# One router product for four batches on column groups of the array, and the softmax bias of layer one moved from VectorE to GpSimd

### What does this kernel compute?

```python
# layer one attention: q, k, v from the normed x and context
scores = where(mask == 0, -1e9, einsum('btd,bsd->bts', q, k) * scale)
cross = einsum('bts,bsd->btd', softmax(scores), v)        # then norm, gate, added to x
# layer one experts: each token goes to 1 of 8
scores_aE = x_aD @ router_DE                              # (1792, 256) @ (256, 8)
vals, idx = top_k(scores_aE, 1)
# layer two: attention without mask, then
logits = einsum('bsd,de->bse', x, Wr) * SCALE             # each token goes to 2 of 8
_, idx = top_k(logits + rb, 2)
```

### What was edited?

The router's weights of both layers are put side by side in one 128 x 32 block per half of the features (16 columns of weights, 16 of zeros). The product is turned round: the weights are the stationary side, and the 112 tokens of a batch move. Four batches are done together in every fourth step, each on 32 columns of the array, so that the result is 128 rows (4 batches x 32) by 112 tokens. ScalarE copies it to memory, TensorE turns it with one transpose after that of the probabilities, and ScalarE reads the 8 columns of each of the four batches. In layer one's attention GpSimd does the two small operations behind the row maximum, in the middle of its root computation.

```diff
@@ -214,7 +214,7 @@
         gates_raw, tanh_g = f.take(4), f.take(4)
-        route_w = [f.take(KD, E), f.take(KD, E)]
+        route_w = f.take(KD, P // GT)
         rb_bc = f.take(E)
@@ -267,6 +267,7 @@
             a.xn = ar.take(2, D)
+            a.logitsT = ar.take(T)
             k = Arena((KT, 0, 1792))
@@ -469,6 +474,12 @@
+        def turned_logits(b):
+
+            if b < NB - 1:
+                return ps[0:T, 5, SJ * T:SJ * T + P]
+            return ps[0:T, 3, 264 + T:264 + T + P]
+
         def load_expert(eng, l, e4, s):
@@ -788,10 +799,9 @@
                     b = i - 5
-                    if has(b):
-                        act.wait_ge(a.router_done.sem, a.router_done.at(b + 1))
-                        nc.scalar.activation(tile_of(logits, b), ps[0:T, 3, 264:264 + E], ACT.Copy,
-                                             scale=1.0 if l.n == 0 else SCALE).then_inc(a.logits_ready.sem, 1)
+                    if has(b) and b % GT == GT - 1:
+                        act.wait_ge(a.router_done.sem, a.router_done.at(b // GT + 1))
+                        nc.scalar.copy(a.logitsT, ps[:, 3, 264:264 + T]).then_inc(a.logitsT_ready.sem, 1)
                     b, v = i + 2, (u + 2) % 4
@@ -805,6 +815,12 @@
                         ins.then_inc(a.q_ready.sem, 1)
+                    b = i - 5
+                    if has(b) and b % GT == GT - 1:
+                        act.wait_ge(a.logits_turned.sem, a.logits_turned.at(b // GT + 1))
+                        turned = turned_logits(b).rearrange("p (b c) -> p b c", b=GT)
+                        nc.scalar.activation(logits[0:T, b + 1 - GT:b + 1], turned[:, :, l.n * E:(l.n + 1) * E], ACT.Copy,
+                                             scale=1.0 if l.n == 0 else SCALE).then_inc(a.logits_ready.sem, 1)
                 loop(body)
@@ -1096,13 +1112,16 @@
-                    if isinstance(i, int) and due(upto(b, NB)):
-                        pe.wait_ge(a.logits_ready.sem, a.logits_ready.at(upto(b, NB)))
-                    if has(b):
+                    if has(b) and b % GT == GT - 1:
                         pe.wait_ge(a.xnT_ready.sem, a.xnT_ready.at(b + 1))
+                        if due(b // GT):
+                            pe.wait_ge(a.logits_ready.sem, a.logits_ready.at(b // GT))
+                        w = P // GT
                         for k in range(KD):
-                            ins = mm(ps[0:T, 3, 264:264 + E], xnT[:, k, b * T:(b + 1) * T], route_w[l.n][:, k], start=(k == 0),
-                                     stop=(k == KD - 1))
+                            for j in range(GT):
+                                ins = mm(ps[j * w:(j + 1) * w, 3, 264:264 + T], route_w[:, k],
+                                         xnT[:, k, (b + 1 - GT + j) * T:(b + 2 - GT + j) * T], start=(k == 0),
+                                         stop=(k == KD - 1))
                         ins.then_inc(a.router_done.sem, 1)
@@ -1133,10 +1152,16 @@
                             pe.wait_ge(a.pT_ready.sem, a.pT_ready.at(b))
+                        if due(upto(b - 5, NB) // GT):
+                            pe.wait_ge(a.logits_ready.sem, a.logits_ready.at((b - 5) // GT))
                         for j in range(SJ):
                             ins = nc.tensor.transpose(ps[0:SR, 5, j * T:(j + 1) * T],
                                                       a.probs[0:T, j * SR:(j + 1) * SR], ident[0:T, 0:T])
                         ins.then_inc(a.pT_done.sem, 1)
+                    b = i - 5
+                    if has(b) and b % GT == GT - 1:
+                        pe.wait_ge(a.logitsT_ready.sem, a.logitsT_ready.at(b // GT + 1))
+                        nc.tensor.transpose(turned_logits(b), a.logitsT, ident).then_inc(a.logits_turned.sem, 1)
                 loop(body)
@@ -1493,17 +1518,13 @@
                                 dve.wait_ge(a.pT_done.sem, a.pT_done.at(b))
+                                dve.wait_ge(a.max_ready.sem, a.max_ready.at(b))
                             dve.nop(nofuse=True)
                             v_.tensor_tensor_reduce(a.probs[0:T], ps[0:T, 4, 0:S], a.mask_add[0:T, v % 2],
-                                                    1.0, -BIG, ALU.add, ALU.max, smax[0:T]).then_inc(own.sem, own.one())
+                                                    1.0, -BIG, ALU.add, ALU.max, smax[0:T]).then_inc(a.smax_ready.sem, 1)
                     newton(1)
-                    if has(b) and l.n == 0:
-                        dve.wait_ge(own.sem, own.total())
-
-                        v_.scalar_tensor_tensor(smax[0:T], smax[0:T], cq[0:T, v:v + 1], cq[0:T, v:v + 1],
-                                                ALU.add, ALU.subtract).then_inc(own.sem, own.one())
                     newton(2)
-                    if has(b):
+                    if has(b) and l.n == 1:
                         dve.wait_ge(own.sem, own.total())
@@ -2019,6 +2040,8 @@
                              channel_multiplier=-1).then_inc(ident_ready, 1)
+            pool.wait_ge(ident_ready, 5)
+            g_.memset(route_w, 0.0).then_inc(ident_ready, 1)
@@ -2028,14 +2051,26 @@
             pool.dma_start(a.vbias, bv.partition_broadcast(P)).then_inc(small_in, 16)
+            pool.wait_ge(ident_ready, 6)
             for n in range(2):
-                pool.dma_start(route_w[n], router_w[n].rearrange("(k p) e -> p k e", p=P)).then_inc(small_in, 16)
+                pool.dma_start(route_w[:, :, n * E:(n + 1) * E], router_w[n].rearrange("(k p) e -> p k e", p=P)).then_inc(small_in, 16)
             pool.dma_start(rb_bc, rb.partition_broadcast(P)).then_inc(small_in, 16)
             pool.dma_start(b1_c, w1_b.rearrange("(k p) -> p k", p=P), allow_slow_non_contiguous=True
                            ).then_inc(small_in, 16)
             def attention(l):
                 a = A[l.n]
+
+                def bias(b):
+
+                    if not has(b):
+                        return
+                    v = b % 4
+                    pool.wait_ge(a.smax_ready.sem, a.smax_ready.at(b + 1))
+                    g_.tensor_scalar(smax[0:T], smax[0:T], cq[0:T, v:v + 1], cq[0:T, v:v + 1], ALU.add, ALU.subtract
+                                     ).then_inc(a.bias_own.sem, 1)
+                    pool.wait_ge(a.bias_own.sem, a.bias_own.at(b + 1))
+                    g_.tensor_scalar(nbias[0:T, v:v + 1], smax[0:T], -SCALE, None, ALU.mult).then_inc(a.max_ready.sem, 1)
@@ -2053,6 +2088,7 @@
                             ins.then_inc(own.sem, own.one())
+                            bias(i)
                             pool.wait_ge(own.sem, own.total())
```

More of the change, by code:

```diff
@@ L295, in flamingo @@
                 a.mask_sum = one_layer("a", "mask_sum", l)
+                a.smax_ready = one_layer("a", "smax_ready", l)
+                a.bias_own = one_layer("a", "bias_own", l)
                 a.mask_stored = one_layer("a", "mask_stored", l)
@@ L323, in flamingo @@
             a.xnturn_done = both_layers("a_xnturn_done", l, NB)
-            a.router_done = both_layers("a_router_done", l, NB)
-            a.logits_ready = both_layers("a_logits_ready", l, NB)
+            a.router_done = both_layers("a_router_done", l, NB // GT)
+            a.logitsT_ready = both_layers("a_logitsT_ready", l, NB // GT)
+            a.logits_turned = both_layers("a_logits_turned", l, NB // GT)
+            a.logits_ready = both_layers("a_logits_ready", l, NB // GT)
             a.xnT_ready = both_layers("a_xnT_ready", l, NB)
@@ L497, in attention_left @@
             eng.wait_ge(a.final_read.sem, a.final_read.at(NB))
-            eng.wait_ge(a.logits_ready.sem, a.logits_ready.at(NB))
+            eng.wait_ge(a.logits_ready.sem, a.logits_ready.at(NB // GT))
             eng.wait_ge(a.xnT_ready.sem, a.xnT_ready.at(NB))
@@ L1234, in shared @@
                     back(l, 0, c)
-                pe.wait_ge(a.logits_ready.sem, a.logits_ready.at(NB))
+                pe.wait_ge(a.logits_ready.sem, a.logits_ready.at(NB // GT))
                 pe.wait_ge(a.xnT_ready.sem, a.xnT_ready.at(NB))
```

### What did one profiled run look like?

The page is one execution under the profiler, slowest core; times in us unless marked ns, Lnnn a source line. Parts: engine busy times, 40 slices in busy tenths (PEclk is TensorE's granted clock), DMA queues, the critical chain, the costliest instruction groups (busy, mean ns, idle before and its releaser), DMA issues.

```text
span 794.8 us, 17816 instructions
## 1 busy us (share of the span) xinstructions
PE 767.0 (97%) x5566; PEld 488.6 (61%) x5566; DVE 512.0 (64%) x1543; ACT 371.4 (47%) x753; POOL 203.8 (26%) x371
## 2 busy tenths in 40 slices
PE   7999999999999999999999999999899999999986
PEld 6788887656655555555678888765534444444444
DVE  4689876472265555553376666659667877787747
ACT  2778875331121221221154555533257777777730
POOL 5433333411112222211011011023213344333310
PEclk9899999999999999999999999999999999999999
DMA  7577678300400010111375673400001111111117
GB/s 195 130 215 211 192 197 308 126 0 0 131 21 28 27 42 27 31 32 32 113 216 163 212 249 116 158 24 1 26 15 49 42 42 48 49 42 42 41 50 250
DMA packets 50774, 77.38 MB, mean 97 GB/s; under 512 B 7830, under 2 KB 33948, under 8 KB 50684
## 3 DMA queue, kind: packets, MB, share of 16 engines
q1 hardware_dynamic: 25936, 37.91, 16.4%
q10 hardware_dynamic: 19612, 24.92, 9.8%
q0 software_dynamic: 5136, 13.41, 5.7%
HBM read 64.39 MB, written 11.83 MB: 96 GB/s over the span
## 4 chain that ended last, share of the span: by engine, by line
PE 80%; DVE 7%; issue 2%; DMA 2%; ACT 1%; POOL 1%; SPq 1%; DVEq 0%; ACTq 0%; POOLq 0%
PE ps L1345 25%; PE ps L1375 12%; PE ps L1197 7%; PE ps L1227 7%; PE ps L1087 4%; PE ps L1387 4%; PE ps L1034 4%; PE ps L1078 3%; PE ps L1157 3%; PE ps L1124 3%; PE ps L1118 2%; PE ps L1065 2%; PE ps L1291 1%; PE ps L1137 1%; PE ps L1104 1%
## 5 line engine op out<-in xcount | busy, mean ns | idle before, releaser
L2136 POOL DMA_INDIRECT returned<-work,ints x48 | 58.3, 1215 | 236.9 <-DVE work L1944 153.7
L1345 PE MATMUL ps<-expert_weights,work 128*32 x720 | 109.0, 595 | 1.6 <-issue 0.7
L1345 PE MATMUL ps<-work 128*32 128x512 f32 x240 | 108.6, 595 | 0.0
L1375 PE MATMUL ps<-expert_weights,work 128*32 (+1 forms) x456 | 106.3, 379 | 2.0 <-ACT xn_turned L896 2.0
L1904 DVE COPY expert_weights<-expert_weights 128x1024 f32 x120 | 81.0, 693 | 41.7 <-PE ps L1345 35.3
L1375 PE MATMUL ps<-work 128*32 128x256 f32 (+1 forms) x624 | 90.9, 379 | 0.0
L1345 PE MATMUL ps<-expert_weights,layer_constants 128*64 x288 | 89.0, 462 | 0.4 <-issue 0.4
L1375 PEld LDWEIGHTS ps<-expert_weights,work 128*32 128x32 f32 (+1 forms) x456 | 55.8, 123 | 53.3 <-issue 25.0
L932 ACT COPY work<-ps 128x512 f32<-128x512 f32 x48 | 28.2, 587 | 115.4 <-PE ps L1387 115.4
L1375 PE MATMUL ps<-xn_turned,work 128*32 128x256 f32 (+1 forms) x312 | 75.2, 379 | 0.0
L1345 PE MATMUL ps<-xn_turned,layer_constants 128*64 128x352 f32 x216 | 73.6, 463 | 0.0
(11 more groups left out here) (341 smaller groups left out, 1740.5 us busy)
## 6 DMA issues: line engine op xcount, KB each, us to landing
expert_weights<-in_L_ffn_W_dram ACTq DMA_DIRECT2D x24, 512.0 KB, 6.1
work<-in_ctx_dram SPq DMA_DIRECT2D x32, 336.0 KB
expert_weights<-in_L_ffn_w_eDF_dram ACTq DMA_DIRECT2D x8, 704.0 KB, 5.2
expert_weights<-in_L_ffn_w_eDF_dram SPq DMA_DIRECT2D x8, 704.0 KB, 9.4
xn_rows<-expert_weights ACTq DMA_DIRECT2D x32, 112.0 KB, 3.5
work<-returned SPq DMA_DIRECT2D x16, 224.0 KB, 4.6
expert_weights<-mask_rows SPq DMA_DIRECT2D x16, 164.1 KB, 4.3
expert_weights<-in_L_ffn_w_eFD_dram ACTq DMA_DIRECT2D x4, 640.0 KB, 9.3
```

The costliest lines, as they stand in the source:

```text
L1345: ins = mm(ps[lo:hi, 2 * half + h, 0:l.FH], m.gT[:, u % 2, k, lo:hi], w, start=(k == 0), stop=(k == KD - 1))
L1375: ins = mm(ps[lo:hi, 7, 0:D], m.midT[:, c, lo:hi], w, start=(c == 0), stop=(c == l.FC - 1))
L2136: g_.indirect_dma_start(out=yg[l.n][:, :], out_offset=bass.IndirectOffsetOnAxis(ap=slot_dest[:, i:i + 1], axis=0), in_=m.yo[:, i % 2], in_ ...
```

### How fast was the old version?

| what | value |
|---|---|
| median of 3 runs | 796.11 us (795.96 to 797.35) |
| profiled execution, its own time | 796.49 us |
| its span | 794.8 us |
| TensorE matmuls busy | 767.0 us, 97% of the span |
| VectorE busy | 512.0 us, 64% |
| ScalarE busy | 371.4 us, 47% |
| GpSimd busy | 203.8 us, 26% |
| TensorE, 60 to 112 us (layer one's attention) | 52.00 of 52.00 us, granted clock 1.00 |
| TensorE, 440 to 505 us (layer two's attention) | 65.00 of 65.00 us, granted clock 1.00 |

### What happened to the run time?

Run time went up by 0.68%.

The changed kernel takes 801.15 us, median of 5 runs (800.48 to 802.64), against 795.96 us before (795.61 to 797.35): 5.2 us longer, ratio 1.0068 with a 95% interval of 1.005 to 1.0087. A second measurement of the same kernel gave 801.01 us and 1.0056 (1.004 to 1.0073). The profiled execution took 802.08 us; its span is 800.3 us.

A forecast was written before the change was run, and what follows sets the result against it. TensorE was taken to bound both attention stages. Saving -4.3, full-step waits +4.3, drain waits +1.8 and saving not had +1.8 made +3.6 us, less about 1.2 for layer one's relief: 798.5 us, range 795.5 to 800.8.

The forecast's parts named there:

- a wait of TensorE at the new transpose: Both layers' attention: TensorE stands until ScalarE's router copy lands, about 1.4 us per full step in layer one, 0.75 in layer two.
- the sum of the forecast's terms: Whole kernel: saving, full-step waits, drain waits and saving not had make +3.6 us, less about 1.2 us.
- the low clock behind a pause of layer two: End of layer two's dispatch: the prediction has no term for the clock there.
- the saving in layer two's steps: Layer two's attention: router time removed should come off the end, 0.54 us per group, at most 4.3 us for eight groups.
- the drains: End of each layer's attention: four groups wait 0.45 us each, 1.8 us; about 0.9 us per layer of saving isn't had.
- the relief: Layer one's steps, above all the ramp: ScalarE and VectorE lose work, so about 1.2 us is taken off.
- what the waits take: TensorE at the new transpose, both layers: 4.3 us in four full steps plus 1.8 us in the drains.
- the price of the products: New router on TensorE: 16 instructions on 32 columns at 0.035 us each, 0.56 us per group.
- The other side: Router and its wait: products at 0.025 us, ScalarE earlier, TensorE stands half as long, 794.0 us; faster by over 0.2%: 0.15.

### Why the time came out above the range

The forecast was slower, 798.5 us with a range of 795.5 to 800.8; the kernel took 801.15 us against 795.96 us before. The direction held, and so did the cause that the forecast named, a wait of TensorE at the new transpose. The size was too small: the sum of the forecast's terms was 2.4 us, and 5.2 us were measured. Two terms of the sum failed most: the low clock behind a pause of layer two, which the forecast put at nothing (1.6 us), and the saving in layer two's steps, which it counted whole (1.2 us too much).

**The main cause: TensorE stands at the new transpose.** The new router takes a group of four batches in every fourth step of the pipeline; of the four groups of a layer two fall into full steps and two into the drain, the steps behind the last scores. The result of each group must be copied to memory by ScalarE and turned by TensorE. The turn sat in TensorE's queue right behind the turned probabilities and ahead of the next scores; ScalarE copied the turned probabilities first and the router's result second. So TensorE had nothing to do eight times in the kernel, for 0.68 to 0.85 us in the four full steps and for 0.37 to 0.94 us in the drains, 5.0 us in all, and each time the turn then took 0.32 us instead of the 0.11 us that it takes where nothing waits for it: 6.6 us together. With this turn, and ScalarE's reading of its result, moved one step later in six of the eight groups, and nothing else changed, the kernel took 795.32 us, against 801.01 us for the whole change measured with it, and 796.18 us when measured again, against 796.50 us for the kernel before: all of the loss is gone. Between the profiled executions about three quarters of what was won back lies where a turn was moved; 1.6 us of it is the clock at the end of layer two's dispatch, of which below. Taking the router's part alone cost the same as the whole (801.19 us), and moving the exponential's bias to GpSimd alone cost nothing (796.50 us against 795.84 us, ratio 1.0007, interval 0.999 to 1.0025).

Where the forecast and the profiled executions part, by stretches (us longer than before; the forecast's terms are put where their work stands; left out are the start of the program and the first steps of layer two, which have no router yet; the slot table is the first product of the experts' dispatch):

| stretch | forecast | measured |
|---|---|---|
| layer one's steps, from the second scores to the last ones, with the relief | -0.1 | -0.35 |
| layer one's drain, from the last scores to the slot table | +1.3 | +2.13 |
| layer two's steps from the first router on | -0.2 | +1.34 |
| layer two's drain and dispatch, to the end of the pause | +1.3 | +0.57 |
| from the pause to the first routed product | 0 | +1.57 |
| sum | +2.4 | +5.26 |

**Right in the sum, partly by luck: what the waits take.** Without the turns' own work I had forecast 1.4 us for a full step of layer one and 0.75 us for one of layer two, 4.3 us for the four groups in full steps, and 1.8 us for the four in the drains. Idle time and the turn's longer duration come to 0.90 and 1.06 us in layer one's full steps and to 0.89 us twice in layer two's, 3.7 us; in the drains they come to 0.59, 1.15, 0.58 and 0.58 us, 2.9 us. So 6.6 us stand against 6.1, but only because layer one's full steps were forecast too long and the rest too short. In layer two the two copies took the 0.6 us forecast (467.84 to 468.44 us); what I had left out is that the turn, standing alone, holds the scores up for all of its 0.32 us.

**Right: the price of the products.** I estimated 0.035 us for each of the 16 instructions on 32 columns; they follow one another at 0.52/16 = 0.033 us. The turn costs 0.11 us where nothing waits for it, against 0.14 forecast.

**Wrong: that the saving would come off the end in layer two.** I counted 0.54 us per group, the old router's 0.31 us of each step in it, on the ground that the chain of waits held only TensorE's lines. A step of layer two without a group has 0.31 us less for TensorE, but went from 6.95 only to 6.85 us. The floor is VectorE's: in each step it takes the row maximum, the roots and the norm in a row, and one of TensorE's products (L1118) waits for it. The trace of before showed it in the steps that have no router yet: they take 6.85 us as well, and their chain of waits runs through VectorE (start us, us, what; L1489 is the row maximum, L1631 the step of VectorE that L1118 waits for):

```profile
417.45 1.28 PE ps L1034 x4
418.73 0.02 issue
418.75 0.55 DVE fixed L1489
...
421.27 0.50 DVE x_stream L1631
421.76 0.25 issue
422.01 1.09 PE ps L1118 x4
...
424.30 1.28 PE ps L1034 x4
```

L1118 begins there 4.56 us behind the scores. In the changed kernel's steps without a group the chain names TensorE, but the same product (now L1137) begins at the same distance, 4.55 us, behind a small gap:

```profile
453.70 1.26 PE ps L1050 x4
...
458.18 0.07 issue
458.25 1.09 PE ps L1137 x4
```

The eight steps of layer two that lost an old router and got no group became 1.3 us shorter in all, where 2.5 us were forecast: the last two gave 0.38 and 0.40 us, the six others 0.5 us together. In layer one the saving did come, and more: those steps went from 6.49 to 6.10 us, 0.39 us each, since the products behind the router became shorter too, 0.89 us instead of 0.98.

**Wrong: nothing for the clock behind a pause.** At the end of layer two's dispatch TensorE has no work for 2.6 us, before and after alike. Before, the granted clock behind it stayed at 1.00. In the changed kernel, when measured twice, and with the router alone, its mean was 0.66, 0.66 and 0.67 over the next 4.5 to 5 us, which is the lower level (1.2 GHz) for part of them. The first eight products of the shared expert behind the pause took 2.85 instead of 1.98 us, and from the end of the pause to the first routed product it was 15.41 instead of 13.84 us, 1.6 us more. With the turn moved one step later that stretch took 13.83 to 13.84 us in all three profiled executions, and with the bias alone 13.83. The Trainium skill, "TensorE: Matmul & The Clock Gate", section "What's actually happening", says that the point at which the clock changes hangs on the phase of a window that runs freely, and varies from run to run. By that rule the drop would be a matter of when the pause falls and could come to any of these kernels; it came in three of three executions with the turn in its first place and in none of five others, which a drop that picks three of eight by chance would do once in 56 times. What decides it was not settled, and whether it came in the runs without a profile is not shown.

**Wrong in size, and partly cancelling: the drains.** Layer one's drain grew by 2.1 us where the terms make 1.3. Its last wait took 1.4 us more than the old router's 0.31 us: from 154.79 to 156.54 us the chain runs through two operations of the shared expert on ScalarE, its copy, and the turn. The wait depends on what ScalarE has queued ahead of the copy, and the drain has more of it than a full step. With that turn moved behind the shared expert's first product, the drain was 0.9 to 1.0 us shorter in the profiled execution; the median was 0.5 us lower (795.66 against 796.18 us), within the spread. GpSimd's bias is in the drain too: it took 76.83 us with the bias alone against 76.34 before, and 77.53 with the router alone against 78.47 with both. Layer two's drain came out better than forecast: by the end of the pause it had cost 0.57 us. About 0.43 us of that is the turn of the layer's third group: with it moved and the last one left in place, 0.13 us remained.

**The 1.2 us taken off for layer one's relief: not shown in the time.** I expected that ScalarE and VectorE with less work would shorten the ramp. With the bias alone the first step of layer one with a router did fall from 7.23 to 6.49 us in the profiled execution, but the drain took 0.49 us more, and the median did not fall (796.50 against 795.84 us).

**The other side.** My strongest way to a faster kernel was products at 0.025 us and a wait half as long. The products took 0.033 us and the waits were whole. With the wait taken out of six groups, the rest of the change is worth nothing measurable: 0.9999 (0.9981 to 1.0016) and 1.0005 (0.9983 to 1.0026) of the time before.

### What carries over to other kernels?

A product that packs several small ones onto column groups gives its result turned, and so adds a copy and a transpose: put the transpose where the copy has long landed, behind at least one large block of other work in TensorE's queue, and look at what the copying engine has queued ahead of the copy. The Trainium skill, "TensorEngine Tiling (Array Packing)", section "PSUM Bottleneck", warns that after a fourfold speed-up of TensorE by tiling the copy out of the accumulators may become the bottleneck. Here the copy's 0.26 us were no load on ScalarE (busy for 370.8 us, 371.4 before), but its place in the order, with the turn behind it, held TensorE up for 1.0 to 1.2 us in a full step. Before counting a saving on a fully busy engine, look for a stretch of the same loop that already lacks the work to be saved: its step time (6.85 us here against 6.95) is the floor of what the saving can give. And where a pause of the busy engine lies on the path, leave room in the range for the clock behind it: it was worth 1.6 us here.

### What did the runs show of the hardware?

- 32-bit products on 32 columns each, four column groups in turn, with 112 moving columns: one instruction every 0.033 us (0.52 us for 16); the old ones, 112 weight columns and 8 moving, one every 0.077 us (0.31 us for 4).
- A 128 x 112 transpose costs TensorE 0.11 us in the stream (467.67 to 467.78 us with the turn moved), and 0.32 us on the chain when it stands alone behind a wait (468.49 to 468.81 us in the change).
- The same pause of 2.6 us was followed by the full clock in five executions and by a mean granted clock of 0.66 or 0.67 over 4.5 to 5 us in three, at a cost of about 1.6 us (15.41 instead of 13.84 us up to the first routed product).
- A step's saving for the fullest engine can stop at another's: 0.31 us less for TensorE shortened layer two's step by 0.10 us and layer one's by 0.39.
